# A transformer block over 32 sequences: the third group's row maxima on ACT's queue, the second gather's indices in their own place, the last feed-forward over two banks

## The diff under test

The third group's row maxima are sent by ACT, right behind its copy to m_parts, instead of by SyncE. The ids get two places, with a semaphore each, and the load of batch 1's ids is issued second in the first round instead of behind the constants. The two feed-forward weights get a semaphore each; in the first round VectorE's and PE's programs are reordered around the remainders, the weight sums, the levels and the transposes of w_proj. In the last iteration with feed-forward work the hidden columns' products alternate between ffn_bank and s_bank[0], and VectorE instead of POOL subtracts their high halves.

```diff
+ACT_SENDS = (2,)
-        ids = sb("ids", [P, NT], I32)
+        ids = sb("ids", [P, 2, NT], I32)
-        proj_w_bank, level_bank = st_bank
+        proj_w_bank, level_bank = pv_bank, ffn_bank
+        ffn_w_in = [sem("w1_in"), sem("w2_in")]
+        ids_in = [sem("ids0_in"), sem("ids1_in")]
...
+        def ffn_out_bank(b, n):
+            return s_bank[0] if b == NB - 1 and n % 2 else ffn_bank
+
+        def hidden_low(eng, b, n):
+            eng.wait_ge(f1_hi, upto(b, 8, n + 1))
+            wait(eng, f2_mm, 8, b if n >= 4 else b - 1, (n - 4) % 8 + 1)
+            u = n % 4
+            eng.tensor_tensor(h_lo[:, 2 * u:2 * u + 2, :], h_full[:, n % 2], h_hi[:, 2 * u:2 * u + 2, :],
+                               ALU.subtract).then_inc(f1_lo, 1)
+
+        def max_out(eng, b, par, g):
+            wait(eng, m_ev, 4, b, g + 1)
+            wait(eng, st_mm, 40, b - 2, 40)
+            dst = q_aug[MAX_ROW:MAX_ROW + 3, par, GH * g:GH * g + GH, :]
+            eng.dma_start(dst.rearrange("p h t -> p (h t)"), m_parts[:]).then_inc(m_in[g], 16)
# SyncE
-                wait_alone(sp, emb_in, 64, b - 1, 64)
+                wait(sp, emb_in, 64, b - 2, 64)
-                    sp.dma_start(ids[:], src).then_inc(ids_in, 16)
+                    sp.dma_start(ids[:, b % 2], src).then_inc(ids_in[b % 2], 16)
-                        if present(mb):
-                            max_out(mb, bp, g % 4)
+                        if present(mb) and g % 4 not in ACT_SENDS:
+                            max_out(sp, mb, bp, g % 4)
                 load_ids(0)
+                load_ids(1)
                 sp.dma_start(raw_attn, w_attn.rearrange("(j p) c -> p j c", p=P)).then_inc(attn_in, 16)
                 sp.wait_ge(emb_in, 64)
                 score_constants(0)
-                load_ids(1)
# GpSimd
-                    pool.wait_ge(ids_in, upto(b, 16, 16))
+                    pool.wait_ge(ids_in[b % 2], upto(b // 2, 16, 16))
-                    if slot in F1_SLOT and present(t - 1):
-                        hidden_low(t - 1, F1_SLOT[slot])
+                    if slot in F1_SLOT and present(t - 1) and t < NB:
+                        hidden_low(pool, t - 1, F1_SLOT[slot])
                 gather(1, 1, range(NT))
-                qk_low(0, 0)
+                for n in (0, 1):
+                    qk_low(0, n)
                 reciprocal_root(1, 0, 0)
-                for n in (1, 2, 3):
+                for n in (2, 3):
                     qk_low(0, n)
# ScalarE
+                for n in range(2):
+                    values(0, 0, n, first_v_bank[n])
                 act.wait_ge(w_mm, 4)
                 act.copy(wp[:], proj_w_bank[:].rearrange("p (c f) -> p c f", c=2)).then_inc(w_ev, 1)
-                for n in range(2):
-                    values(0, 0, n, first_v_bank[n])
...
                             max_rows(mb, g % 4)
+                            if g % 4 in ACT_SENDS:
+                                max_out(act, mb, mb % 2, g % 4)
-                            act.activation(h_full[:, n % 2, i, :], ffn_bank[:, 256 * i:256 * i + 256], ACT.Relu,
+                            act.activation(h_full[:, n % 2, i, :], ffn_out_bank(b, n)[:, 256 * i:256 * i + 256], ACT.Relu,
# VectorE
-                dve.wait_ge(ffn_w_in, 32)
+                dve.wait_ge(ffn_w_in[n], 16)
+                    if slot in F1_SLOT and t == NB:
+                        hidden_low(dve, b, F1_SLOT[slot])
                 qk_remainder(0, 0, first_qk_bank[0])
+                qk_remainder(0, 1, first_qk_bank[1])
                 dve.wait_ge(emb_in, 128)
                 for n in range(2):
                     statistics(emb[:, 1], 0, (2 * n, 2 * n + 1), 1, 4 * n)
-                qk_remainder(0, 1, first_qk_bank[1])
+                qk_remainder(0, 2, first_qk_bank[2])
                 sum_weights(0)
-                qk_remainder(0, 2, first_qk_bank[2])
+                qk_remainder(0, 3, first_qk_bank[3])
                 sum_weights(1)
-                qk_remainder(0, 3, first_qk_bank[3])
-                levels()
                 for n in range(UNITS):
                     max_unit(0, n)
                 normalise(emb[:, 1], 0, range(NT), 1, ln1_done)
                 for n in range(UNITS, LEAD):
                     max_unit(0, n)
+                levels()
# TensorE
-                if n >= 1:
+                bank = ffn_out_bank(b, n)
+                if bank is ffn_bank and b < NB - 1 and n >= 1:
                     pe.wait_ge(f1_relu, upto(b, 16, 2 * n))
+                elif n >= 2:
+                    pe.wait_ge(f1_relu, upto(b, 16, 2 * n - 2))
...
-                pe.wait_ge(proj_in, 16)
-                chunk(proj_w_bank, [raw_proj[:, i, P * c:P * c + P] for c in range(CC) for i in range(2)])
                 for n in range(2):
                     pe.wait_ge(qk_r, n + 1)
                     v_project(0, n, first_v_bank[n])
-                pe.wait_ge(w_step, W_SUMMED)
-                pe.matmul(level_bank[:, 0:2], ones, w_sum[:], start=True, stop=True).then_inc(w_mm, 1)
                 for n in range(UNITS + 2):
                     s_unit(0, n)
+                    if n == 4:
+                        pe.wait_ge(qk_r, 3)
+                        pe.wait_ge(proj_in, 16)
+                        chunk(proj_w_bank, [raw_proj[:, i, P * c:P * c + P] for c in range(CC) for i in range(2)])
+                        pe.wait_ge(v_ev, 1)
+                        pe.wait_ge(w_step, W_SUMMED)
+                        pe.matmul(level_bank[:, 0:2], ones, w_sum[:], start=True, stop=True).then_inc(w_mm, 1)
...
-                pe.wait_ge(w_step, W_LEVELS)
```

More of the change, by code:

```diff
@@ L244, in block_program @@
         inv_scratch = nc.dram_tensor("inv_scratch", [CC, 8, 1, T], F32, kind="Internal").ap()
-        attn_in, ffn_w_in, bias_in = sem("attn_in"), sem("ffn_w_in"), sem("bias_in")
+        attn_in, bias_in = sem("attn_in"), sem("bias_in")
+        ffn_w_in = [sem("w1_in"), sem("w2_in")]
         const_ok = sem("const_ok")
@@ L253, in block_program @@
         proj_in = sem("proj_in")
-        ids_in = sem("ids_in")
+        ids_in = [sem("ids0_in"), sem("ids1_in")]
         emb_in = sem("emb_in")
@@ L317, in spread @@
                     sp.dma_start(dst.rearrange("p h t -> p (h t)"), parts[:, n, part, :]).then_inc(aug_in[n], 16)
[L319 to L323, removed]
             def score_constants(par):
@@ L407, in first_round @@
                 sp.dma_start(b2_row[:], b2.rearrange("(a c) -> a c", a=1).to_broadcast([P, C])).then_inc(bias_in, 16)
-                max_out(0, 0, 0)
+                if 0 not in ACT_SENDS:
+                    max_out(sp, 0, 0, 0)
             first_round()
@@ L439, in gather @@
                         out=emb[:, par, j, :], out_offset=None, in_=table,
-                        in_offset=bass.IndirectOffsetOnAxis(ap=ids[:, j:j + 1], axis=0)).then_inc(emb_in, 16)
+                        in_offset=bass.IndirectOffsetOnAxis(ap=ids[:, par, j:j + 1], axis=0)).then_inc(emb_in, 16)
             def zero_future(b, n):
@@ L459, in qk_low @@
                                    ALU.subtract).then_inc(qk_lo, 1)
[L461 to L466, removed]
             def add_b2(b, par, j):
@@ L586, in first_round @@
                 act.dma_start(raw_w1.rearrange("p (j c) -> p j c", c=C),
-                              w1.rearrange("(j p) c -> p j c", p=P)).then_inc(ffn_w_in, 16)
+                              w1.rearrange("(j p) c -> p j c", p=P)).then_inc(ffn_w_in[0], 16)
                 act.dma_start(raw_w2.rearrange("p (j c) -> p j c", c=FF),
-                              w2.rearrange("(j p) c -> p j c", p=P)).then_inc(ffn_w_in, 16)
+                              w2.rearrange("(j p) c -> p j c", p=P)).then_inc(ffn_w_in[1], 16)
                 act.dma_start(raw_proj, w_proj.rearrange("(j p) c -> p j c", p=P)).then_inc(proj_in, 16)
@@ L595, in first_round @@
                     qk_middle(0, n)
+                for n in range(2):
+                    values(0, 0, n, first_v_bank[n])
                 act.wait_ge(w_mm, 4)
                 act.copy(wp[:], proj_w_bank[:].rearrange("p (c f) -> p c f", c=2)).then_inc(w_ev, 1)
-                for n in range(2):
-                    values(0, 0, n, first_v_bank[n])
                 max_rows(0, 0)
+                if 0 in ACT_SENDS:
+                    max_out(act, 0, 0, 0)
             def iteration(t, par):
@@ L1012, in ffn_in @@
                     for k, (xx, c) in enumerate(terms):
-                        ins = pe.matmul(ffn_bank[:, 256 * i:256 * i + 256], w1T[:, c, P * f:P * f + P],
+                        ins = pe.matmul(bank[:, 256 * i:256 * i + 256], w1T[:, c, P * f:P * f + P],
                                         xx[:, c, 256 * half:256 * half + 256], start=(k == 0),
```

## What the kernel has to compute

```python
h = take(weight, x)                                   # 32 x 512 x 256
q, k, v = split(einsum('btc,fc->btf', layernorm(h), W_attn), 3)
scores = q k^T / 4 + slopes * (key - query);  -inf where key > query
h = h + einsum('btc,oc->bto', softmax(scores) v, W_proj)
Wq = clip(round(W / (mean|W| + 1e-5)), -1, 1)         # W1 and W2
h = h + relu(layernorm(h) W1q^T + b1) W2q^T + b2      # 1024 hidden columns
```

## Baseline

| | |
|---|---|
| time, median of 3 runs | 2094.06 us (2091.97 to 2098.28) |
| profiled execution, its own time | 2094.42 us |
| its span | 2092.7 us |
| PE busy | 1996.1 us, 95% |
| DVE busy | 1525.3 us, 73% |
| ACT busy | 1384.2 us, 66% |
| POOL busy | 1414.5 us, 68% |
| mean granted clock of PE | 0.982 |

### Its profile

One profiled execution on the slowest core, in us unless ns is written; L12 is line 12 of the kernel. 1 busy time (PEld: TensorE's weight loads), 2 busy tenths in 40 slices (PEclk: granted clock), 3 DMA queues, 4 the chain that ended last, 5 costly groups with the idle time before them and its releaser, 6 DMA issues.

```text
span 2092.7 us, 49451 instructions
## 1 busy us (share of the span) xinstructions
PE 1996.1 (95%) x16562; PEld 1415.8 (68%) x16562; DVE 1525.3 (73%) x5339; ACT 1384.2 (66%) x2762; POOL 1414.5 (68%) x2701
## 2 busy tenths in 40 slices
PE   4789999999999999999999999999999999999996
PEld 3447776667777767767777767677777676777765
DVE  4777777787777777777787777777777778777641
ACT  1457776667677667777666767666777766677762
POOL 3347776676777667777667777667677766777663
PEclk8899999999999999999999999999999999999997
DMA  6332333332333333333333333333323333323310
GB/s 142 75 92 84 96 101 111 91 93 83 92 101 114 104 93 88 87 86 114 106 96 94 89 86 101 111 91 94 94 83 99 113 107 91 94 82 98 92 43 29
DMA packets 190162, 195.77 MB, mean 94 GB/s; under 512 B 44058, under 2 KB 165018, under 8 KB 189850
## 3 DMA queue, kind: packets, MB, share of 16 engines
q1 hardware_dynamic: 182180, 173.45, 29.5%
q0 software_dynamic: 6144, 16.79, 2.7%
q10 hardware_dynamic: 1584, 2.36, 0.6%
HBM read 37.85 MB, written 17.83 MB: 27 GB/s over the span
## 4 chain that ended last, share of the span: by engine, by line
PE 63%; POOL 13%; SPq 8%; issue 6%; DMA 5%; DVE 3%; ACT 1%; POOLq 0%; ACTq 0%; DVEq 0%
PE pv_bank L945 12%; PE st_bank L905 10%; PE acc_bank L1033 9%; PE s_bank L927 9%; PE ffn_bank L1013 7%; SPq L317 7%; PE front_bank L962 5%; PE front_bank L972 4%; POOL h_lo L465 4%; POOL prob L452 3%; POOL parts L458 3%; POOL res L472 2%; DMA q_aug<-m_parts 2%; PE front_bank L953 2%; PE acc_bank L986 1%
## 5 line engine op out<-in xcount | busy, mean ns | idle before, releaser
L673 DVE CUSTOM_DVE_ANT_0 s_bank<-s_bank,mask 128x512 f32<-128x512 f32 (+3 forms) x2048 | 960.8, 511 | 232.4 <-PE s_bank L927 228.3
L567 ACT ACTIVATE prob<-st_bank 128x512 f32<-128x512 f32 x1280 | 734.4, 598 | 231.1 <-PE st_bank L905 224.5
L452 POOL TENSOR_SCALAR_AFFINE_SELECT prob<-prob 128x256 f32<-128x256 f32 (+1 forms) x1280 | 458.3, 368 | 349.0 <-ACT prob L567 342.0
L905 PE MATMUL st_bank<-q_aug,k_aug 112*128 112x128 bf16 (+3 forms) x3584 | 509.0, 247 | 18.6 <-DMA q_aug<-m_parts 18.2
L927 PE MATMUL s_bank<-k_aug,q_aug 102*128 102x512 bf16 (+3 forms) x2048 | 494.1, 302 | 16.4 <-DVE row_max L673 9.2
L905 PEld LDWEIGHTS st_bank<-q_aug,k_aug 112*128 112x128 bf16 (+1 forms) x3584 | 233.1, 98 | 219.4 <-ACT prob L567 99.6
L465 POOL TENSOR_TENSOR h_lo<-h_full,h_hi 128x512 fp32r<-128x512 f32 x256 | 328.1, 1282 | 78.0 <-ACT h_hi L653 77.9
L945 PE MATMUL pv_bank<-prob,v_aug 128*32 128x512 f32 (+3 forms) x4096 | 357.7, 444 | 5.1 <-POOL prob L452 5.1
L1013 PE MATMUL ffn_bank<-x2T_hi,w1T 128*128 128x256 f32 x1024 | 291.6, 317 | 2.4 <-ACT h_full L649 2.0
L673 DVE DVE_READ_ACCUMULATOR2_ANT row_max<- 128x1 f32 x2048 | 284.0, 139 | 0.7
L649 ACT ACTIVATE h_full<-ffn_bank,b_col 128x256 f32<-128x256 f32 x512 | 215.4, 474 | 94.0 <-PE ffn_bank L1013 78.8
(11 more groups left out here) (145 smaller groups left out, 2853.0 us busy)
## 6 DMA issues: line engine op xcount, KB each, us to landing
q_aug<-parts SPq DMA_DIRECT2D x384, 128.0 KB, 2.4
k_aug<-parts SPq DMA_DIRECT2D x384, 128.0 KB, 2.8
res<-emb SPq DMA_DIRECT2D x32, 512.0 KB, 5.0
yT<-y_raw SPq DMA_DIRECT2D x128, 128.0 KB
inv_denom<-inv_scratch SPq DMA_DIRECT2D x64, 256.0 KB
out<-res SPq DMA_DIRECT2D x32, 512.0 KB, 2.9
emb<-table,ids POOLq DMA_INDIRECT x128, 2.9
q_aug<-m_parts SPq DMA_DIRECT2D x128, 12.0 KB
```

Of the source, the lines that this page charges most:

```text
L452: pool.affine_select(out=v, in_=v, compare_op=ALU.is_ge, fill=0.0, base=0, pattern=pat, channel_multiplier=-1).then_inc(zero_done, 1)
L567: act.activation(prob[:, m, :], st_bank[n % 2][:], ACT.Exp).then_inc(exp_done, 1)
L673: ins = dve.tensor_tensor_reduce(bank_cols, bank_cols, mask[:, T - w:T], 1.0, MASKED, ALU.add, ALU.max, row_max[:, g % 2, GH * h + qb:GH * ...
L905: ins = pe.matmul(st_bank[n % 2][:, col + a - q0:col + z - q0], k_aug[0:rows, par, GH * g + h, q0:q0 + P], q_aug[0:rows, par, GH * g + h, ...
```

## Measured

New time over old: 0.9858, so faster.

The changed kernel takes 2065.07 us (median of 4 runs, 2062.81 to 2065.68) against 2093.68 us before: 28.6 us less, a ratio of 0.9858 with a 95% interval of 0.984 to 0.9876. The forecast was 2071 us.

A forecast was written before the change was run, and what follows sets the result against it. Between its first and last few tens of microseconds the kernel was taken as bound by PE, busy 95%. Gains of 9 (start), 11 (middle) and 3 us (end) sum to 23 us, giving 2071 us, range 2058 to 2085.

The forecast's parts named there:

- the middle: Iterations: PE's waits for row maxima sent behind SyncE's spreads; 14 us removed, 3 us given back by ACT's issues, 11 us gained.
- the start: First round: indices loaded first end the second gather's wait; first row maximum at about 40, 9 us gained.
- the end: Last feed-forward: two banks and VectorE's subtraction cut steps of 2.5 us to about 2.1, some 3 us gained.
- The feared case: ACT's 32 issues delay exponentials and PE's stalls stay: 25 us added against 12 gained, 2107 us; chance of slower 0.05.

## Looking back

### Why the prediction was right

The forecast was 2071 us, 23 us less than before; 2065.07 us was measured, 28.6 us less. **The main cause of the measured gain is the third group's row maxima leaving in time.** With that one edit on the old kernel the time fell from 2096.15 to 2074.53 us, and with it alone taken out of the new kernel the time was 2086.65 us instead of 2065.07. The forecast named this as the largest term, and its direction was right in all three places. Its mechanism held in the middle and, in part, at the start; at the end the number came out for another reason than the one given. Two of the three sizes were off, in opposite directions: the middle gave 11 us more than forecast and the start some 5 us less, so that the sum came as close as it did is partly luck.

**The middle: forecast 11 us, measured 22.2.** The forecast took PE's matmul rows, 18.2 us of waits for the row maxima, kept 14 of them, and took off 3 for ACT's issues. Both steps failed in size.
- The matmul rows understate the stall. The iterations of batches 3, 4 and 6, in which a matmul waited 1.51, 1.64 and 1.49 us, were 1.67, 1.81 and 1.67 us longer than the same iterations after: some 0.16 us more than the wait, and so in 12 of the 15 iterations with such a wait. Another 12 waits showed on the weight loads alone, and those iterations lost 0.12 to 0.31 us each. The weight loads' own waits, 26.6 us in 29 places against 18.2 in 17, are too high in turn: each began 0.28 us before the matmul's (1.93 against 1.65 us at 1211.81), while the trace still counts the matmul ahead of it as busy, and was 0.10 to 0.16 us longer than what its iteration lost. About 1.6 us of the 22.2 is the lower clock behind one stall, told in the last section. The stall of batch 0, 1.70 us, went as well, but its iteration became no shorter (64.50 us before, 64.62 after). The Trainium skill says in "Perfetto Trace Analysis", section "Tensor Engine Instruction (MATMUL, LD_WEIGHTS)", that a matmul's end is estimated and not observed; the 0.16 us a stall would fit that, but no run here shows that it is their cause.
- Which stalls are long was not asked. In 11 of the 30 iterations before, the send began more than 2.4 us late, and in all 11 one of the spreads' issues took 1.0 to 2.1 us where 0.6 is usual; in the other 19 it began 1.2 to 2.3 us late, and they lost at most 0.8 us each. What makes an issue run long is not shown.
- ACT gave nothing back. Its sends take 0.755 us each, and still 24 of the 30 iterations after take 61.16 to 61.19 us; with SyncE as the sender ahead of its spread, and no send on ACT, most took 61.17 to 61.19 us too. ACT is idle for 680 us of the span, mostly waiting for PE; ahead of its exponentials it waited 224.5 us for PE's score units before, and 222.0 after. The issue fits into such waits. The feared case, in which 25 us of issues would delay the exponentials, did not occur.

That ACT's own queue was wanted is not shown and not so: with SyncE sending the maxima and its second spread moved behind them the kernel took 2065.26 us.

**The start: forecast 9 us, measured 4.2 to 5.0.** The failed step is that the constants and weights "fill the queues until about 35" and the first row maximum comes at 40. Removing the wait for the indices moved the gather from 33.29 to 17.49 us and the second remainder from 41.79 to 28.83. But PE's wait for the spread of that remainder, whose last issue ended at 33.9, ended only at 43, and the first row maximum came at 43.84. The windows after show why (per stretch: length, busy us of each engine, then PE's granted clock, the DMA engines' share and GB/s):

```profile
14.00:25.00 11.00, 4.36 (x14) 3.54 (x15) 6.02 (x16) 2.46 (x3) 5.22 (x6) 1.00 1.05 151
25.00:35.00 10.00, 8.46 (x44) 7.14 (x42) 4.25 (x12) 3.26 (x6) 3.13 (x4) 1.00 1.05 250
35.00:44.00 9.00, 0.90 (x2) 0.14 (x2) 4.83 (x4) 2.38 (x5) 2.77 (x3) 0.65 1.15 224
```

The DMA engines are full from 14 to 44 us; in the kernel before, their share from 35 to 44 was 0.43. Work that starts earlier here puts its transfers into the same 30 us: the spreads to k_aug, where the trace shows their landing, landed 5.8 us after their issue in this stretch, by the median, against 2.8 over the run. With the indices back in their old place the first row maximum came at 47.33 us and the time was 2070.13 us in one run, so their place is most of the start's gain. Its size varies between executions: the first row maximum came at 48.84 and 50.80 with the old first round, and at 43.84, 43.24 and 42.94 with the new one, which is 5.0 to 7.9 us earlier and still short of 9. That fewer transfers in this stretch would give the rest was not tried.

**The end: forecast 3 us, measured 2.9.** From the last projection to the last addition the old feed-forward took 29.3 us, and 28.5 us in the run that changed only the sender; with two banks it took 26.8 us in all four runs that had them. That is 1.7 to 2.5 us, and it repeats. The rest of the 2.9 lies ahead of the feed-forward and goes up and down between runs, by more than 1 us.

The step behind the number failed, though. The forecast set an old step of 2.5 us, from one low half to the next, against 2.1 us of PE's work (its own two groups, 1.0 and 1.23, add up to 2.23). The 2.5 is a mean over two levels of PE's clock. The second and third of the old low halves (the first began at 2068.68), then the windows of the old end:

```profile
2071.75 1.28 POOL L465 TENSOR_TENSOR h_lo<-h_full,h_hi 128x512 fp32r<-128x512 f32 x1 [1.79 <-ACT h_hi L653]
...
2074.97 1.29 POOL L465 TENSOR_TENSOR h_lo<-h_full,h_hi 128x512 fp32r<-128x512 f32 x1 [0.58 <-ACT h_hi L653]
```

```profile
2068.68:2075.00 6.32, 5.30 (x28) 4.97 (x28) 0.00 (x0) 2.91 (x6) 3.94 (x5) 0.68 0.00 0
2075.00:2086.00 11.00, 10.74 (x84) 10.04 (x84) 0.69 (x1) 7.30 (x15) 7.78 (x7) 1.00 0.01 1
```

And the two windows from the first low half to the last, after:

```profile
2042.30:2047.45 5.15, 3.71 (x31) 3.74 (x32) 1.98 (x4) 2.81 (x7) 0.00 (x0) 1.00 0.00 0
2047.45:2057.40 9.95, 8.87 (x74) 8.69 (x74) 4.06 (x6) 7.16 (x15) 0.00 (x0) 1.00 0.01 2
```

The first two old steps took 3.07 and 3.22 us, the first at a granted clock of 1.2 GHz and the second with the rise to 2.4 GHz in it; the other five, at 2.4 GHz, took 2.21 on average. The new steps took 2.16 us on average, all at 2.4 GHz. So, step against step at one level of the clock, little gain is left; most of what the feed-forward gained goes with no step running at 1.2 GHz any more. In the four runs with two banks the clock was back at 2.4 GHz 8.1 to 9.5 us after the last projection, in the two with one bank 11.6 and 12.8 us after it. The matmuls running ahead into the second bank may have brought that about; no run separates the two. VectorE's subtraction took 0.69 us where POOL's had taken 1.28, but it also stood in the way: in VectorE's program the second half's x2T_lo comes behind the first low half, and PE waited 1.3 to 1.7 us for it in the four runs with two banks, and in the two with one bank not at all.

### What to carry to other kernels

Where one sequencer issues nearly all transfers, look at the small ones with a near deadline, and measure from the moment their data is ready to the moment their issue begins: here 12 KB with four slots to go began 1.2 to 3.4 us late, behind other issues, in every batch but the last. Here reordering the queue and another engine with idle time cured it equally well. Size such a stall from the lengths of iterations with and without it: the matmuls' idle time (18.2 us in all) came out too low here and the weight loads' waits (26.6 us) too high. Before two steps are compared, see that both ran at the same granted clock; and before a start is credited with an earlier gather, see whether the DMA engines have room in the stretch that it moves into.

### What was not expected

One stalled iteration was longer than its stall. Behind the stall of 1.65 us that ends at 1211.81 in the kernel before, PE's granted clock fell to the lower of its two levels, 1.2 GHz, for most of a stretch; a group of 16 matmuls on pv_bank then took 1.79 us, and 1.07 in all but one of the others. The windows of the kernel before:

```profile
1209.50:1212.00 2.50, 0.85 (x10) 0.54 (x9) 2.50 (x9) 1.94 (x4) 2.30 (x5) 1.00 0.43 127
1212.00:1215.50 3.50, 3.50 (x27) 1.88 (x25) 0.98 (x5) 0.82 (x2) 1.29 (x2) 0.58 0.35 96
1215.50:1219.00 3.50, 3.50 (x27) 2.55 (x26) 2.29 (x9) 2.77 (x6) 0.65 (x2) 0.93 0.56 157
```

That iteration took 64.6 us, 3.4 more than the same one after, and others with stalls of 1.5 to 1.6 us took 62.8 to 63.0. With the sender put back to SyncE it happened once too in the 30 iterations, behind the longest stall of that run, 2.30 us, in an iteration of 65.2 us. Removing the stalls removed this as well: in the changed kernel the granted clock is 1.00 in every stretch of 61 us from 127 to 1957 us.
